# Cross attention: inverse row sums spread over the partitions by DMA through HBM, or by transposes

### What is the reference?

```python
hidden_states = jnp.concatenate([context, latents], axis=1)
q = (latents @ Wq).reshape(b, q_len, N_KV_HEADS, N_GROUPS, HEAD_DIM)
k = (hidden_states @ Wk).reshape(b, kv_len, N_KV_HEADS, HEAD_DIM)
v = (hidden_states @ Wv).reshape(b, kv_len, N_KV_HEADS, HEAD_DIM)
scores = jnp.einsum('bqhgd,bkhd->bhgqk', q, k) * scale
attn = jax.nn.softmax(scores.astype(jnp.float32), axis=-1).astype(q.dtype)
out = jnp.einsum('bhgqk,bkhd->bqhgd', attn, v)
```

### What does the change do?

The four transposes and ScalarE's copy are left out. SyncE stores the 112x4 inverse row sums to an HBM tensor of 448 floats (two of them in turn), waits until this store has landed, waits for the division before, and loads the 448 floats back into all 128 partitions of a new tile `inv_wide`. VectorE's division reads the raw output in PSUM itself, and the inverses from `inv_wide` with a stride of four elements, since the store writes them in the order of the tile. TensorE's row sum transposes wait for the division before in place of the copy before.

```diff
+            def widen_inverse(unit, j):
+                k = (j - 1) % 2
+                need(sp, rinv_ok, unit, NJ, j)
+                sp.nop().then_inc(issue, 1)
+                sp.dma_start(inv_dram[k].rearrange("(p q) -> p q", p=PAIR), rinv[:]).then_inc(inv_out, 16)
+                need(sp, inv_out, unit, 16 * NJ, 16 * j)
+                sp.nop().then_inc(issue, 1)
+                need(sp, o_ok, unit, NJ, j - 1)
+                sp.nop().then_inc(issue, 1)
+                sp.dma_start(iwide[:], inv_dram[k:k + 1].broadcast_to([P, NQ])).then_inc(inv_in, 16)
...
                     if not (first and j == 0):
+                        widen_inverse(unit, j)
                         store(unit, j)
...
-            def out_raw(unit, j):
-                need(act, pv_ok, unit, CHUNKS, j * NCH)
-                need(act, o_ok, unit, NJ, j - 1)
-                nc.scalar.activation(oraw[:], acc[:, (j - 1) % 2, 0:NQ], ACT.Copy).then_inc(acc_out, 1)
...
             def divide(unit, j):
-                need(dve, sb_ps, unit, NJ, j)
-                need(dve, acc_out, unit, NJ, j)
+                need(dve, inv_in, unit, 16 * NJ, 16 * j)
+                need(dve, pv_ok, unit, CHUNKS, j * NCH)
                 need(dve, o_out[(j - 1) % 2], unit, 16 * NJ // 2, 16 * ((j - 1) // 2))
-                nc.vector.tensor_tensor(ost[:, (j - 1) % 2], acc[:, j % 2, 0:NQ], oraw[:], ALU.mult).then_inc(o_ok, 1)
+                k = (j - 1) % 2
+                nc.vector.tensor_tensor(ost[:, k].rearrange("d (q p) -> d q p", q=4),
+                                        acc[:, k, 0:NQ].rearrange("d (q p) -> d q p", q=4),
+                                        iwide[:].rearrange("d (p q) -> d q p", q=4), ALU.mult).then_inc(o_ok, 1)
...
             def turn_sum(unit, j):
                 need(pe, sum_ok, unit, NJ * NMAX, j * NMAX)
-                need(pe, acc_out, unit, NJ, j - 1)
+                need(pe, o_ok, unit, NJ, j - 1)
...
-            def wide_sum(unit, j):
-                need(pe, rinv_ok, unit, NJ, j)
-                widen(acc[:, j % 2], rinv, sb_ps)
...
-                    if n == 3 and before:
-                        wide_sum(unit, j)
...
             turn_sum(TAIL, 0)
-            wide_sum(TAIL, 0)
```

More of the change, by code:

```diff
@@ L691, in latest, with cross_attention @@
     return max(x for x in range(below) if x % step == residue)
-def cross_attention(nc, split, ident, ctx_dram, xn2T, q_dram, oT_dram):
+def cross_attention(nc, split, ident, ctx_dram, xn2T, q_dram, oT_dram, inv_dram):
     with ExitStack() as stack:
@@ L719, in cross_attention @@
         rinv = m.sb("inv_rowsum", [PAIR, 4])
-        oraw = m.sb("out_raw", [P, NQ])
+        iwide = m.sb("inv_wide", [P, NQ])
         ost = m.sb("out_stage", [P, 2, NQ])
@@ L733, in cross_attention @@
         hi_ok, lo_ok, sum_ok, pv_ok = (m.sem(n) for n in ("weights_hi", "weights_lo", "keysum", "pv"))
-        st_ps, rsum_ok, rinv_ok, sb_ps = (m.sem(n) for n in ("sum_turned", "rowsum", "inv_rowsum", "inv_wide"))
-        acc_out, o_ok, issue = m.sem("out_raw"), m.sem("out_staged"), m.sem("load_issued")
+        st_ps, rsum_ok, rinv_ok = (m.sem(n) for n in ("sum_turned", "rowsum", "inv_rowsum"))
+        o_ok, issue, inv_out, inv_in = (m.sem(n) for n in ("out_staged", "load_issued", "inv_stored", "inv_wide_in"))
         o_out = [m.sem(f"out_stored{k}") for k in range(2)]
@@ L798, in _ @@
             sequences(sp, run)
+            widen_inverse(TAIL, 0)
             store(TAIL, 0)
@@ L893, in period @@
                             high_kv(unit, j, n)
-                        if n == 0 and before:
-                            out_raw(unit, j)
                         if n == 1:
@@ L937, in _ @@
                 high_weights(TAIL, -1, p)
-            out_raw(TAIL, 0)
         @block.vector
@@ L1511, in build @@
         query_projection(nc, mats["xn2T"], mats["w_q"], mats["q"], split, mats["w_k"], mats["w_v"], mats["ctx"])
-        cross_attention(nc, split, mats["ident"], mats["ctx"], mats["xn2T"], mats["q"], mats["oT"])
+        cross_attention(nc, split, mats["ident"], mats["ctx"], mats["xn2T"], mats["q"], mats["oT"], mats["inv"])
     output_and_experts(nc, mats["ident"], mats["x1"], mats["oT"], mats["w_o2"], mats["w_er"], mats["w_eb"], out)
@@ L1549 @@
     mats = {k: nc.dram_tensor(k, v.shape, mybir.dt.float32, kind="ExternalInput").ap() for k, v in lay.items()}
-    for name, shape in (("x1", (NTOK, D)), ("xn2T", (P, DC, NTOK)), ("q", (2, P, H2, NTOK)), ("oT", (P, H2, NTOK))):
+    for name, shape in (("x1", (NTOK, D)), ("xn2T", (P, DC, NTOK)), ("q", (2, P, H2, NTOK)), ("inv", (2, NQ)), ("oT", (P, H2, NTOK))):
         mats[name] = nc.dram_tensor(name, shape, mybir.dt.float32, kind="Internal").ap()
```

### Where does the old version spend its time?

One profiled execution on the slowest core, in us unless ns is written; L12 is line 12 of the kernel. 1 busy time (PEld: TensorE's weight loads), 2 busy tenths in 40 slices (PEclk: granted clock), 3 DMA queues, 4 the chain that ended last, 5 costly groups with the idle time before them and its releaser, 6 DMA issues. The chain is left out here.

```text
span 3098.1 us, 54346 instructions
## 1 busy us (share of the span) xinstructions
PE 2952.3 (95%) x17542; PEld 2673.0 (86%) x17542; DVE 2124.4 (69%) x2680; ACT 1710.4 (55%) x2672; POOL 1569.0 (51%) x1161
## 2 busy tenths in 40 slices
PE   7996989999999999999999999999999999988978
PEld 6775979998999999999999999999899999976866
DVE  4552237877877787778778777877787777882334
ACT  2332236656666666657666656666666666662321
POOL 0002224646575755647575746575656657552230
PEclk9997999999999999999999999999999999998989
DMA  1105650202021111111120202021211111004521
GB/s 59 36 24 203 242 183 16 60 19 61 20 69 31 49 40 40 40 40 40 49 60 19 61 19 61 19 62 30 57 40 40 40 40 40 19 16 144 195 72 42
DMA packets 277156, 185.14 MB, mean 60 GB/s; under 512 B 216944, under 2 KB 248160, under 8 KB 275760
## 3 DMA queue, kind: packets, MB, share of 16 engines
q1 hardware_dynamic: 262656, 147.46, 17.3%
q10 hardware_dynamic: 13440, 31.20, 2.7%
q0 software_dynamic: 816, 3.19, 0.3%
HBM read 128.60 MB, written 49.55 MB: 58 GB/s over the span
## 5 line engine op out<-in xcount | busy, mean ns | idle before, releaser
L821 POOL TENSOR_TENSOR ca_keysum<-ca_keysum,ca_weights 128x448 f32<-128x448 f32 (+1 forms) x704 | 1111.3, 1579 | 59.7
L986 DVE TENSOR_TENSOR ca_weights_lo<-ca_weights,ca_weights_hi 128x896 fp32r<-128x896 f32 (+1 forms) x448 | 611.8, 1372 | 59.6 <-ACT ca_weights_hi L873 59.4
L859 ACT ACTIVATE ca_weights<-ca_bank 128x448 f32<-128x448 f32 (+1 forms) x832 | 443.0, 542 | 303.3 <-PE ca_bank L88 276.8
L960 DVE TENSOR_TENSOR ca_keymax<-ca_bank,ca_keymax 128x448 f32<-128x448 f32 (+1 forms) x704 | 436.6, 620 | 154.9 <-ACT ca_weights L859 138.9
L86 PE MATMUL ca_bank<-split_w_hi,split_ctx_hi 128*128 128x256 f32 (+1 forms) x1664 | 475.3, 286 | 1.4 <-DVE ca_keymax L960 1.4
L971 DVE TENSOR_TENSOR ca_weights<-ca_weights,ca_max_wide 128x1792 f32<-128x1792 f32 (+1 forms) x256 | 419.2, 1659 | 77.8 <-PE ca_max_wide L1128 77.8
L88 PE MATMUL ca_bank<-split_w_hi,split_ctx_lo 128*128 128x256 f32 (+1 forms) x1664 | 466.5, 280 | 0.0
L87 PE MATMUL ca_bank<-split_w_lo,split_ctx_hi 128*128 128x256 f32 (+1 forms) x1664 | 465.5, 280 | 0.0
L873 ACT ACTIVATE ca_weights_hi<-ca_weights 128x896 fp32r<-128x896 f32 (+1 forms) x448 | 401.7, 897 | 115.2 <-PE ca_out L88 91.6
L818 POOL TENSOR_TENSOR ca_keysum<-ca_weights 128x448 f32<-128x448 f32 x64 | 74.3, 1161 | 675.7 <-ACT ca_weights L865 675.7
L86 PE MATMUL ca_bank<-split_ctx_hi,split_w_hi 128*128 128x384 f32 (+1 forms) x1024 | 355.8, 347 | 12.5 <-DMA ca_ident<-ident 12.5
(11 more groups left out here) (167 smaller groups left out, 5461.5 us busy)
## 6 DMA issues: line engine op xcount, KB each, us to landing
split_ctx_raw<-ctx SPq DMA_DIRECT2D x45, 768.0 KB, 5.7
q<-qp_q_stage_hi ACTq DMA_DIRECT2D x32, 448.0 KB, 2.5
q<-qp_q_stage_lo ACTq DMA_DIRECT2D x32, 448.0 KB, 2.6
ca_q_hi<-q SPq DMA_DIRECT2D x64, 224.0 KB, 3.5
ca_q_lo<-q SPq DMA_DIRECT2D x64, 224.0 KB, 3.7
oT<-ca_out_stage SPq DMA_DIRECT2D x64, 224.0 KB, 2.8
oe_o_raw<-oT SPq DMA_DIRECT2D x32, 448.0 KB, 3.5
split_ctx_raw<-ctx SPq DMA_DIRECT2D x15, 696.0 KB, 4.6
```

Source lines behind the costliest of these rows:

```text
L821: nc.gpsimd.tensor_tensor(su[0:w], su[0:w], pr[0:w, c], ALU.add).then_inc(sum_ok, 1)
L859: nc.scalar.activation(pr[0:w, c], bank[0:w, c % NBANK, 0:NQ], ACT.Copy).then_inc(s_out, 1)
L960: nc.vector.tensor_tensor(mx[0:w], bank[0:w, c % NBANK, 0:NQ], pr[0:w, 0] if c == 1 else mx[0:w], ALU.max).then_inc(max_ok, 1)
L986: nc.vector.tensor_tensor(ptl[0:w, s], pr[0:w, c:c + n], pth[0:w, s].bitcast(F32), ALU.subtract).then_inc(lo_ok, 1)
```

### How long did it take before?

| what | value |
|---|---|
| time, median of 3 | 3099.05 us |
| the profiled execution's own time | 3099.89 us |
| its span in the trace | 3098.1 us |
| granted TensorE clock, mean | 0.983 |
| PE busy, whole span | 2952.3 us (95%) |
| DVE busy, whole span | 2124.4 us (69%) |
| ACT busy, whole span | 1710.4 us (55%) |
| window 520 to 2800 us (nearly all of cross attention): PE, DVE, ACT busy | 2231.28, 1797.34, 1461.32 us of 2280 |
| granted clock in that window | 1.00 |
| DMA share of 16 engines in that window | 0.16 |
| end of the reciprocal to start of `divide`, even unit at 1425.76 us | 6.4 us |
| the same, odd unit at 1464.80 us | 5.2 us |

### What did the forecast say?

The prediction took TensorE to bound the cross attention, busy 2231 of 2280 us. Its terms, -26 us for the transposes and +5 us at the end, gave -21 us, 3078 us; it predicted 3077 us, range 3064 to 3091 us.

### Faster or slower?

Change in run time: -0.72%.

The changed kernel takes 3075.67 us (median of 4 runs, 3072.92 to 3079.54), the kernel before on the same chip 3099.29 us. The ratio is 0.9928, with a 95% interval of 0.9911 to 0.9945: faster by 0.7%, 23.6 us. The profiled execution took 3072.92 us with a span of 3071.1 us; it was the fastest of the four, so the spans (3098.1 and 3071.1 us) differ by 27.0 us, somewhat more than the medians. The forecast was 3077 us.

A forecast was written before the change was run, and what follows sets the result against it.

The forecast's parts named there:

- each unit gains the 0.40 us: Cross attention, TensorE: without the four transposes the next matmul starts at 1426.31 not 1426.71, 26 us over 64 units.
- ScalarE's copy lies off the path: Cross attention, ScalarE: the dropped copy of 0.54 us is off the path.
- a round trip of 5.4 us: Reciprocal to division: store 2.3 us, waking SyncE some 0.3 us, load 2.8 us; 5.4 us in all.
- a wait of 0 to 1 us: VectorE before the division: reciprocal ends 5.2 us earlier in odd units, 6.4 us in even ones; wait 0 to 1 us.
- Up to 2.5 us of delay would be absorbed: Behind VectorE's division: gaps of 1.7 us, and TensorE needs the last results about 0.9 us later.
- at a round trip of 9 us the change would be slower: Strongest counter-case: VectorE's low weight parts 1.3 us late in 32 odd units, +42 us, 3120 us; chance of slower 0.10.
- The 1.7 us of gaps on VectorE behind the division: VectorE behind the division: idle gaps of 1.7 us, counted towards the up to some 2.5 us of absorbed delay.
- The exposed round trip at the end costs 5 us: End of the cross attention stage: nothing hides the round trip, 5.4 less about 0.6 us, plus 5 us once.

### Why was the prediction right?

The main cause of the measured outcome is that TensorE, the limit in three of four units, no longer does the four transposes of the inverse row sums: with them alone put back into the changed kernel it took 3092.5 us instead of 3075.7 us, 16.9 of the 23.6 us gained over 3099.3 us. Below, a unit's time is the distance between the starts of two neighbouring reciprocals on VectorE. The 16 sequences have four units each, 0 to 3, and the loop over sequences jumps back behind unit 3, 13 times.

- *TensorE is the limit, and each unit gains the 0.40 us by which the transposes shift the next matmuls; 26 us in 64 units.* Right in the mechanism and in the size of one unit: the distance between the reciprocals of neighbouring units fell from 33.48 to 33.07 us and from 38.14 to 37.76 us. Wrong in the count. In unit 2 of each sequence, which also splits half of the next context, ScalarE was already busy for 14.0 of 14.5 us behind the transposes, and TensorE's wait at the end of the stage grew from 0.61 to 1.02 us; the distance stayed at 39.05 us. That ScalarE is the limit there is read from the traces, not tested. These 16 units, 6 us of the forecast gain, gave 1.3 us. The busy share of a window of 2280 us (2231 us) hid this; one timeline of unit 2 shows it.
- *ScalarE's copy lies off the path.* Right: with it put back the kernel took 3073.2 us, no more than without.
- *A store, a wait and a load make a round trip of 5.4 us, against 5.2 and 6.4 us that pass anyway between reciprocal and division, so a wait of 0 to 1 us.* Right in sum (5.4 us from the store's issue; a wait of 0.2 to 1.2 us in 16 units, none in 47), and by luck: two errors cancel. The store landed after 1.4 us instead of the estimated 2.3 us, and the load after 3.5 us instead of 2.8 us. The query load of the same 224 KB, 3.5 us, was the row to take for the load. The Trainium skill, DMA: Bandwidth & Descriptors, section Anatomy of one DMA — SWDGE (gpsimd) path, gives about 2.0 us as the fixed part of a DMA issued by GpSimd, most of it the write's receipt. The 1.8 KB store here goes by SyncE's queue, another path, and took 1.4 us from issue to landing.
- *The division itself was taken to be as long as before.* It went from 0.60 to 0.98 us, because of the reordered reading, in which the inverses are taken at every fourth float: with all operands read contiguously it took 0.62 us, and the kernel's time stayed at 3075.6 us. The Trainium skill, SBUF — State Buffer, in the note on cachelines of the section on the port swizzle, says that accesses that each cross into a new 16-byte line pay a penalty. A stride of four floats is such a case by that sentence, and the 0.36 us more for 448 elements agree with it.
- *Up to 2.5 us of delay would be absorbed, and at a round trip of 9 us the change would be slower, 3120 us.* The direction was right and the slack too large. With the load done twice in series the round trip was 8.5 to 9.5 us (medians of the kinds of unit) and the kernel took 3197.9 us; odd units absorbed 0.6 to 1.8 us only. A term was missing too: in that run TensorE's clock fell to the lower of its two levels in 12 stretches, some 20 us by my estimate from the granted clock. The change works with a margin of about a microsecond. The 1.7 us of gaps on VectorE behind the division were also misread for an odd unit. In the kernel before, the unit whose division starts at 1397.68 us has two gaps there before its keys are done, 1.0 us together:

```profile
1400.40 0.56 DVE L947 TENSOR_TENSOR ca_k_lo<-ca_bank,ca_k_hi 128x384 fp32r<-128x384 f32 x1 [0.66 <-ACT ca_k_hi L848]
1403.35 0.58 DVE L947 TENSOR_TENSOR ca_k_lo<-ca_bank,ca_k_hi 128x404 fp32r<-128x404 f32 x1 [0.37 <-ACT ca_k_hi L848]
```

- *The exposed round trip at the end costs 5 us.* Right: the last division waited 5.5 us instead of 1.1 us and was itself 0.4 us longer; from the last reciprocal to the end of the span it took 305.6 us instead of 300.7 us.
- *Not foreseen: the pass over the loop's jump gained 15.5 us in 15 intervals, where 0.40 us each make 6.0 us.* SyncE now issues the loads of the next context later against ScalarE's jump: 0.2 to 1.1 us before ScalarE's last instruction ends, in all 13 rounds, instead of 2.4 us in all of them. ScalarE's idle time behind the jump fell from between 3.9 and 5.6 us to between 2.5 and 3.9 us. It stayed short with the transposes or ScalarE's copy put back (2.6 to 4.5 and 2.4 to 3.5 us). With nothing but these loads (1.5 MB) moved behind the jump, the kernel before went from 3099.6 to 3096.5 us and this idle time to 2.2 to 2.5 us. The Trainium skill, Runtime: NRT & Kernel Launch, section on instruction fetch mechanics, says that a taken branch to a target outside the loaded pages makes a DMA fetch it before execution goes on; the traces agree in that a few instruction packets move around the jump and that the stall follows the load on the DMA engines. That the fetch itself is what the loads hold up is not shown.
- Of the 9.5 us beyond the transposes in these intervals, 4.9 us are thus accounted for. Another 3.8 us are a wait of TensorE for the maxima in unit 0: 0.42 to 0.48 us in 14 units in the kernel before, with the later loads too, and 0.18 us in the changed kernel and in each variant of it, with transposes or copy too. It follows ScalarE, whose copy of the last two chunks of scores starts after an idle time of 1.27 us in these units of the kernel before and of 0.99 us in the changed kernel. What part of the change shortens that was not found.

So the forecast of 3077 us (the terms add up to 3078 us) met 3075.7 us with a loss (unit 2, 5 us) and an unforeseen gain (the jump, 9 us) that partly offset each other: its mechanism holds, and its agreement to 1.3 us is in part luck.

### What carries over to other kernels?

Work taken from the limiting engine pays only in the stages where that engine is the limit, so count the units by kind and look at one timeline of each kind; the share over the whole stage doesn't tell. A detour through HBM of some 5.5 us can replace TensorE's work when the reader comes that late in any case, but measure the margin: here a second load in series, 3.7 us more, turned a gain of 24 us into a loss of 100 us, part of it because TensorE's clock fell behind the longer waits. Large loads issued just ahead of a loop's jump can be tried behind it: here that gave 3.1 us in the kernel before and nothing in the changed one.

### What did the runs show of the hardware?

- A store of 1.8 KB (16 bytes from each of 112 partitions) landed in 1.4 us (median), and from its issue to the issue of the load that waits for it 1.55 us passed; the load of 1.8 KB repeated into 128 partitions took 3.5 us, as long as a load of 224 KB of separate data.
- A VectorE multiply of 128x448 float32 took 0.98 us with one SBUF operand at a stride of 16 bytes and the other operands in four runs of 112 columns, 0.62 us with all of them contiguous.
- ScalarE came back 3.9 to 5.6 us after the last instruction of the loop body while 1.6 MB of loads filled the DMA engines (82% of 16 engines in a window of 6 us), and after 2.2 to 2.5 us when they were nearly idle (3%).
- With waits of 1.2 and 1.0 us on TensorE 2.5 us apart, its granted clock fell from 1.00 to 0.50 and was back at 1.00 about 3.5 us later; there were 12 such stretches in the run with two loads in series, none in the same part of the kernel before.
